# Fourteen matmuls whose result is never read, ahead of the gate logits in each routing step from the third on

## The chip, the cores and the metric

One core of a Trainium2 chip runs the whole layer in one launch. The metric is the device time of one execution in microseconds. Three runs of the kernel before are given; the profile is of one further execution.

## The reference

One layer on x of shape (2, 256, 56, 56), batch, channels, height, width, 6,272 tokens in all:

```
x = x + conv(_ln_c(x))                 # 7x7 neighbourhood attention, 8 heads of 32, then w_proj
t = tokens(x)                          # (2, 3136, 256)
t = t + ffn(_ln_t(t))                  # 8 experts, the best 2 of each token
...
gate_logits = xf @ Wg + bg
top_w, top_i = top_k(gate_logits, 2);  top_w = softmax(top_w)
for e in range(8):
    h = gelu(xf @ W1[e] + b1[e], approximate=False)
    out += w_dense[:, e:e+1] * (h @ W2[e] + b2[e])      # 256 -> 1024 -> 256
```

Everything is float32. The output has the shape of x.

## The kernel before

Five engines run programs of their own and meet at semaphores. There are three stages in a row. Stage A (to about 165 us) makes queries, keys and values and stores them in HBM; it also splits the experts' first weights into a high and a low float16 half, `w1s`, which stay in SBUF. Stage B (to about 445 us) does the attention and writes its rows, before projection, to HBM. The third, `routed_experts`, has two parts: the routing, which this change is in, and the experts.

**The routing** goes over the 49 blocks of 128 tokens in 14 steps (`STEPS_C`). `SIZES` says how many blocks a step has: 1, 2, then eleven times 4 (`GPS`), then 2. Step i does this, each engine in its own order:

- SyncE loads the attention rows and the rows of x, stores x plus attention to `out`, and in the last steps loads the second weights, all some steps ahead.
- TensorE, in one pass of its loop: `project(i+1)` (the attention's last projection of the next step: for each block a bias matmul at L1315 and two float32 matmuls at L1317), `rank(i-1)` (L1331 and L1334: how many tokens ahead of each one chose the same expert), `turn_xn(i)` (float32 transposes of the normalised rows at L1300), `turn_attention(i+2)` (transposes of attention rows, also L1300), and `gate_logits(i)` (L1345: float32 matmuls of 8 columns each into the PSUM bank `ps_g`). In the last pass `turn(0)`, the transpose of the first expert tile, stands ahead of `gate_logits`.
- VectorE: `residual(i)` (L1660 and the statistics of the normalisation), `scales(i)`, then for the step before `choose` (the two best experts from `ps_g`, and with it the semaphore `hot_ok`), `low_half` and `place` (L1709 to L1715: from the ranks to a row number for each token and choice).
- ScalarE: `roots`, `normalise`, `take_xn` (L1504: copies what `turn_xn` left in PSUM), `take_attention` (L1478), `high_half`.
- POOL: `send_rows` (L1571), an indirect DMA for each block and choice, eight in a step of four blocks. They write the normalised rows to `slots` in HBM, sorted by expert. The rows wait in a ring of six steps' buffers (`XS_RING`); who wants to write a buffer again waits until its transfers have landed.

`gate_logits(i)` waits for `xt_ok`, ScalarE's copy in `take_xn(i)`, and for `hot_ok` of the step before. `choose` waits for `gate_logits` of its step, `rank` for `choose`, `place` for `rank`, and `send_rows` for `place`. There is no wait in the program by which TensorE would wait for POOL's transfers, but for the ring.

**The experts** then take tiles of 256 rows, all of one expert but for a few of two: `up` (L1393), Gelu on ScalarE (L1551), `down` (L1407), and the weighted sum into `out` by POOL (a product at L1603, then an indirect DMA with addition at L1595). The first tiles need only the rows of the first five steps. The order of the instructions on each engine is written by hand throughout.

Of the kernel before, what the change touches and what calls it, by code (L numbers as in the profile page):

```python
# [60 lines left out]
WCH = EW // 2  # L61
MAXT = (TOKENS + ST - 1) // ST
LIST_STEP, EARLY = 4, 8
assert LIST_STEP < XS_RING
LISTED = 128 * sum(SIZES[:LIST_STEP + 1])
EARLY_MAX = LISTED // ST
# [927 lines left out]
def routed_experts(nc, x, attn, w2, b1, b2, ident16, out, slots_dram, spare, carry, w1s, w2s, keep, op):  # L994

    with ExitStack() as c:
        def sb(name, shape, dt):
            return c.enter_context(nc.sbuf_tensor(name, shape, dt))

        def sem(name):  # L1000
            return c.enter_context(nc.semaphore(name))
# [26 lines left out]
        start = sb("c_start", [1, NT], F32)  # L1028
# [11 lines left out]
        ps_a, ps_p, ps_x, ps_g, ps_r = ps[:, 0:2, :], ps[:, 2:4, :], ps[:, 4:6, :], ps[:, 6, :], ps[:, 7, :]  # L1040
# [28 lines left out]
        hot_ok = sem("c_hot_ok")  # L1069
# [11 lines left out]
        def groups(i):  # L1081
            return SIZES[i]
# [74 lines left out]
        def landed(n):  # L1157

            return sum(32 if m in halves else 16 for m in range(n % U, n + 1, U))
# [27 lines left out]
        with nc.Block() as block:  # L1187
# [108 lines left out]
            def _(pe):  # L1296
# [6 lines left out]
                def turn_attention(i):  # L1303
                    pe.wait_ge(a_in[i % 2], 16 * (i // 2 + 1))
                    if i:
                        pe.wait_ge(at_ok, i)
                    turn_rows(ps_a, a_sb[:, i % 2], groups(i), a_tr)

                def project(i):
                    pe.wait_ge(at_ok, i + 1)  # L1310
                    if i:
                        pe.wait_ge(add_ok, i)
                    for g in range(groups(i)):
                        out = ps_p[:, g // 2, (g % 2) * C:(g % 2 + 1) * C]
                        pe.matmul(out, even[:, :], b_rows[:, :], start=True, stop=False)  # L1315
                        for k in range(KC):
                            last = pe.matmul(out, at[:, k, g * 128:(g + 1) * 128], w_p[:, k, :], start=False, stop=k == KC - 1)  # L1317
                    last.then_inc(p_ok, 1)

                def turn_xn(i):  # L1320
                    pe.wait_ge(xn_ok, i + 1)
                    if i:
                        pe.wait_ge(xt_ok, i)
                    turn_rows(ps_x, xn[:, i % 2], groups(i), x_tr)

                def rank(i):
                    pe.wait_ge(hot_ok, i + 1)
                    if i:
                        pe.wait_ge(pos_ok, i)
                    n = 2 * groups(i)  # L1330
                    pe.matmul(ps_r[:, 0:(n + 1) * E], tri_sb[:, 0, :],  # L1331
                              hot[:, i % 2, 0:n + 1].rearrange("p b e -> p (b e)"), start=True, stop=False)
                    for b in range(1, n + 1):
                        last = pe.matmul(ps_r[:, b * E:(n + 1) * E], tri_sb[:, 1, :],  # L1334
                                         hot[:, i % 2, 0:n + 1 - b, :].rearrange("p b e -> p (b e)"),
                                         start=False, stop=b == n)
                    last.then_inc(rank_ok, 1)

                def gate_logits(i):
                    pe.wait_ge(xt_ok, i + 1)  # L1340
                    if i:
                        pe.wait_ge(hot_ok, i)
                    for g in range(groups(i)):
                        for k in range(KC):
                            last = pe.matmul(ps_g[:, g * E:(g + 1) * E], xt[:, k, g * 128:(g + 1) * 128], w_g[:, k, :],  # L1345
                                             start=k == 0, stop=k == KC - 1)
                    last.then_inc(g_ok, 1)

                def turn(m):

                    pe.wait_ge(rows_in[m % U], landed(m))
                    for h in range(2):
                        for q in range(4):
                            last = pe.transpose(ps_t[:, (4 * h + q) * 128:(4 * h + q + 1) * 128],
                                                xg16[:, m % U, h, q * 128:(q + 1) * 128], id_e[:, :])
                    last.then_inc(rows_tr, 1)
# [8 lines left out]
                for i in range(STEPS_C):  # L1365
                    if i + 1 < STEPS_C:
                        project(i + 1)
                    if i:
                        rank(i - 1)
                    turn_xn(i)  # L1370
                    if i + 2 < STEPS_C:
                        turn_attention(i + 2)
                    if i == STEPS_C - 1:
                        pe.wait_ge(keep_in, 32)
                        turn(0)
                    gate_logits(i)

                def up(m, e, first):
# [60 lines left out]

                pe.wait_ge(rows_ok, 1)  # L1440
                turn(1)
                pe.wait_ge(list_ok, 1)
                pe.wait_ge(add_ok, STEPS_C)
# [4 lines left out]
                for n in range(NT):  # L1448
                    if n + 1 == EARLY:
                        pe.wait_ge(list_ok, 2)  # L1450
                    if n == LOOPED - E:
                        pe.wait_ge(halves_ok, 2)
                    if LOOPED - E <= n < LOOPED:
                        of_half.append(expert_of_half(len(of_half)))
                    if n < E:
                        pe.wait_ge(w2_free, 2 * (n + 1))
                    if n + 1 == NT:
                        pe.wait_ge(gs_ok, HC)
                        down(n, n % 2, now)
                    elif n + 1 in halves:  # L1460
                        u = 2 * (n + 1 - PAIR0)
                        after = (of_half[u], of_half[u + 1])
                        up_halves(n + 1, after, now)
                        now = after
                    else:
                        e = expert(n + 1)
                        up(n + 1, e, False)
                        if n + 2 < TURNED:
                            turn(n + 2)
                        down(n, n % 2, now)  # L1470
                        now = (e, e)
# [602 lines left out]
```

## Time and profile before

| | us |
|---|---|
| median of 3 runs | 1154.57 |
| lowest and highest | 1152.88, 1155.44 |
| profiled execution, first to last instruction (its span) | 1203.5 |

The profiled execution is one that ran while every instruction and transfer was recorded; its own time is not given beside its span, and the span alone is longer than the three runs. Times in the profile are microseconds from the span's start. A row of the timeline has the start, the duration, the engine, the line of the kernel, the operation, what it writes and reads, how many were merged, and in brackets the idle time of the engine ahead of it with what ended it. "PE" is TensorE, "PEld" its weight loads, DVE is VectorE, ACT ScalarE, POOL GpSimd. Starts of matmuls are recorded, their ends are modelled, and matmuls overlap, so the time that one holds TensorE is read from start to start. A float32 matmul shows as two records, a transpose as one.

### The profile page before, as it was taken

The page shows a single profiled execution, that of the slowest core. Times are in us where ns is not written, and L with a number is a line of the kernel's source. Part 1 is how long each engine was busy: PE and PEld are TensorE (multiplying, and loading weights), DVE is VectorE, ACT ScalarE, POOL GpSimd, SP SyncE. Part 2 cuts the span into 40 slices and gives each one's busy share as a digit, 9 for nine tenths or more (in the row PEclk, how much of TensorE's full clock was granted, in tenths as well). Part 3 has the DMA queues.
Part 4 walks back from the last instruction along what each step waited for, and adds up shares of the span by engine and source line. Part 5 has one row for each costly group of instructions (what it writes and reads, how often), then busy time and mean ns, then how long its engine had stood idle before and what let it go on. Part 6 is the DMA issues. An engine that isn't in the chain of part 4 may idle for free. (4 is left out here: it accounts for less than half of the span.)

```text
span 1203.5 us, 36681 instructions
## 1 busy us (share of the span) xinstructions
PE 1081.0 (90%) x11665; PEld 947.0 (79%) x11665; DVE 734.4 (61%) x2676; ACT 748.2 (62%) x1776; POOL 722.9 (60%) x782
## 2 busy tenths in 40 slices
PE   4898879998999979777669999999999999999995
PEld 2666669898989968666557888888888888888985
DVE  7887878899889856555646754444444444444341
ACT  3666578898889855334357655555555555555862
POOL 6323356676666633655656766666666666666574
PEclk9999989999989989777769999999999999999998
DMA  6889898787878747666746745433343444353423
GB/s 178 245 245 268 235 250 206 197 204 193 201 183 207 193 108 240 222 196 210 211 153 179 164 66 74 57 52 55 52 56 56 56 50 52 52 122 56 113 33 36
DMA packets 199420, 172.22 MB, mean 143 GB/s; under 512 B 74990, under 2 KB 189470, under 8 KB 198886
## 3 DMA queue, kind: packets, MB, share of 16 engines
q1 hardware_dynamic: 158198, 127.79, 40.0%
q0 software_dynamic: 21984, 31.18, 14.9%
q10 hardware_dynamic: 19104, 11.52, 4.5%
q8 instruction: 77, 1.26, 0.4%
q14 instruction: 57, 0.47, 0.1%
HBM read 94.61 MB, written 63.58 MB: 131 GB/s over the span
## 5 line engine op out<-in xcount | busy, mean ns | idle before, releaser
L1551 ACT ACTIVATE c_xn<-ce_ps,keep_b 128x256 f16<-128x256 f32 x392 | 201.7, 515 | 216.6 <-PE ce_ps L1393 216.3
L1407 PE MATMUL ce_ps<-w2s,c_xn 128*128 x1696 | 282.1, 272 | 0.0
L1882 DVE TENSOR_TENSOR c_x<-c_xt,c_xn 128x256 f16<-128x256 f32 x424 | 183.1, 435 | 161.0 <-ACT c_xt L1551 137.2
L984 POOL TENSOR_TENSOR b_p<-b_s,b_p 128x392 f16<-128x392 f32 x196 | 178.9, 933 | 97.4 <-DVE b_p L871 85.0
L1407 PE MATMUL ce_ps<-w2s,c_x 128*128 x848 | 231.1, 273 | 0.0
L1393 PE MATMUL ce_ps<-o_a_attn,w1s 128*128 128x256 f16 x1968 | 222.2, 273 | 1.9 <-DVE c_x L1882 1.9
L1393 PEld LDWEIGHTS ce_ps<-o_a_attn,w1s 128*128 x1968 | 185.3, 98 | 32.1 <-issue 2.7
L1551 ACT ACTIVATE c_xt<-ce_ps,keep_b 128x256 f32<-128x256 f32 x392 | 204.1, 521 | 0.0
L1407 PEld LDWEIGHTS ce_ps<-w2s,c_xn 128*128 128x128 f16 x1696 | 164.1, 98 | 22.0 <-issue 0.2
L1595 POOL DMA_INDIRECT out<-c_xs,o_a_attn x90 | 146.8, 1632 | 49.2 <-issue 19.9
L930 ACT ACTIVATE b_s<-b_s,b_neg_max 128x196 f32<-128x196 f32 x392 | 159.0, 459 | 0.3 <-DVE b_neg_max L852 0.2
L1571 POOL DMA_INDIRECT slots<-c_xs,c_slot x98 | 100.9, 1030 | 96.3 <-DVE c_slot L1715 70.4
L852 DVE CUSTOM_DVE_ANT_1 b_s<-b_ps_s,bias 128x196 f32<-128x196 f32 x392 | 130.8, 358 | 25.3 <-PE b_ps_s L777 22.2
L961 ACT COPY b_pt<-b_ps_p 98x512 int32<-98x512 int32 x196 | 114.5, 584 | 34.8 <-PE b_ps_p L791 26.4
L791 PE MATMUL b_ps_p<-h_ident,b_p 128*128 128x128 f16 x1568 | 123.7, 223 | 1.2 <-POOL b_p L984 1.0
L777 PE MATMUL b_ps_s<-h_k,h_q 128*128 128x196 f16 (+1 forms) x784 | 116.8, 274 | 7.3 <-PEq L773 3.1
L1603 POOL TENSOR_SCALAR c_xs<-c_xs,e_gate 128x256 f32<-128x256 f32 x102 | 100.6, 1000 | 37.5 <-DVE c_xs L1899 35.4
L809 PE MATMUL b_ps_o<-h_v,b_pt 98*128 98x66 f16 (+1 forms) x2352 | 107.0, 195 | 16.1 <-PEq L802 16.0
L791 PEld LDWEIGHTS b_ps_p<-h_ident,b_p 128*128 128x128 f16 x1568 | 106.9, 100 | 2.5 <-POOL b_p L984 1.2
L809 PEld LDWEIGHTS b_ps_o<-h_v,b_pt 98*128 98x128 f16 x2352 | 93.2, 99 | 17.9 <-issue 17.9
L1899 DVE SCALAR_TENSOR_TENSOR c_xs<-ce_ps,o_x 128x512 f32<-128x512 f32 x49 | 33.9, 691 | 109.2 <-PE ce_ps L1407 100.2
L1407 PEld LDWEIGHTS ce_ps<-w2s,c_x 128*128 128x128 f16 x848 | 82.9, 98 | 9.1
(195 smaller groups left out, 1771.3 us busy)
## 6 DMA issues: line engine op xcount, KB each, us to landing
h_v<-v_rows SPq DMA_DIRECT2D x196, 99.5 KB
a_w_in<-in_w SPq DMA_DIRECT2D x16, 512.0 KB, 4.6
c_w_in<-in_w SPq DMA_DIRECT2D x16, 512.0 KB
v_rows<-h_v_sb SPq DMA_DIRECT2D x14, 455.0 KB, 7.7
a_x<-in_x SPq DMA_DIRECT2D x14, 448.0 KB, 6.1
qk_hi<-h_o_hi SPq DMA_DIRECT2D x14, 448.0 KB, 5.2
qk_lo<-h_o_lo SPq DMA_DIRECT2D x14, 448.0 KB, 7.4
attn<-o_a_attn ACTq DMA_DIRECT2D x192, 32.0 KB, 5.1
```

Of the source, the lines that this page charges most:

```text
L777: mm = pe.matmul(ps_s[:, j % 4, u * KEYS:(u + 1) * KEYS], q[0:rows, s, hp].rearrange("p h (q t) -> p t (h q)", t=COLS)[:, t, :], k[0:rows, ...
L791: last = pe.transpose(ps_p[:, j % 2, m * LANES:(m + 1) * LANES], p16[:, j % RING, half * K2 + u * KEYS + n * CK:][:, 0:128], id_b[:, :])
L809: last = pe.matmul(ps_o[:, n % 2, hp * PVW:hp * PVW + width], pt_sb[:, j % 4, 4 * u + 2 * half + m, :], v_st[:, t, m, at:at + width], star ...
L852: dve.tensor_tensor_reduce(out=s_sb[:, j % RING, u * KEYS:(u + 1) * KEYS].rearrange("p (r w) -> p r w", w=KCOL), in0=ps_s[:, j % 4, u * KE ...
L930: act.activation(p, p, ACT.Exp, bias=neg_max[:, j % RING, u:u + 1], scale=-1.0).then_inc(p_ok, 1)
L961: act.copy(pt_sb[:, ev % 4, :, :].rearrange("p m q -> p (m q)").bitcast(I32), ps_p[0:CK, ev % 2, :].bitcast(I32)).then_inc(pt_ok, 1)
L984: pool.tensor_tensor(p16[:, m % RING, K2:2 * K2], s_sb[:, m % RING, :], p16[:, m % RING, 0:K2], ALU.subtract).then_inc(lo_ok, 1)
L1393: mm = pe.matmul(ps_h[:, hc % 4, 0:ST], w1s[:, bass.ds(e, 1), w, a:a + 128].rearrange("p a n -> p (a n)"), rows_of_tile(m, 2 * p + k), sta ...
L1407: mm = pe.matmul(ps_y[:, s, h * C:(h + 1) * C], g[:, s, hc, h * 128:(h + 1) * 128], w2s[:, bass.ds(experts[h], 1), w, a:a + C].rearrange(" ...
L1551: last = act.activation(dst, ps_h[:, hc % 4, 0:ST], ACT.Gelu, bias=b1_sb[:, bass.ds(e * HC + hc, 1)], scale=1.0 / WSCALE)
L1595: pool.indirect_dma_start(out=out, out_offset=bass.IndirectOffsetOnAxis(ap=at_token, axis=0), in_=y_f[:, n % 4, h, :], in_offset=None, com ...
L1882: dve.tensor_tensor(g_lo[:, s, hc, :], gf[:, hc % 4, :], g_hi[:, s, hc, :], ALU.subtract).then_inc(gs_ok, 1)
```

## The change

TensorE's program gets a function `stay_warm`, called in steps 3 to 12 between the transposes and the gate logits. It waits for `hot_ok` of the step before, as `gate_logits` itself does, and issues 14 float16 matmuls of 128 by 128 weights and 512 columns, both from `w1s`, into the bank `ps_g`. The gate logits then write that bank anew from its start, so the result of the 14 is never read. Nothing else is touched.

```
+WARM_FROM, WARM = 3, 14
...
+                def stay_warm(i):
+
+                    pe.wait_ge(hot_ok, i)
+                    for _ in range(WARM):
+                        pe.matmul(ps_g[:, :], w1s[:, 0, 0, 0:128], w1s[:, 0, 0, 0:512], start=True, stop=True)
...
                     if i == STEPS_C - 1:
                         pe.wait_ge(keep_in, 32)
                         turn(0)
+                    elif i >= WARM_FROM:
+                        stay_warm(i)
                     gate_logits(i)
```

## Rows read from the trace of the kernel before

**Rows 1.** The page: its head, granted clock in 40 slices, and one group (busy, mean ns)

```profile
span 1203.5 us, 36681 instructions
...
PEclk9999989999989989777769999999999999999998
...
L1571 POOL DMA_INDIRECT slots<-c_xs,c_slot x98 | 100.9, 1030 | 96.3 <-DVE c_slot L1715 70.4
```

**Rows 2.** By stretch: length; PE, PEld, DVE, ACT, POOL busy; clock; DMA share; GB/s

```profile
455.00:484.00 29.00, 27.24 (x198) 23.34 (x199) 20.72 (x101) 17.27 (x29) 11.28 (x12) 1.00 0.79 257
485.00:605.00 120.00, 87.48 (x480) 74.25 (x478) 64.75 (x294) 47.51 (x72) 74.17 (x73) 0.74 0.66 208
640.00:1160.00 520.00, 516.81 (x4926) 453.83 (x4925) 240.97 (x593) 312.59 (x857) 349.50 (x390) 1.00 0.44 74
```

**Rows 3.** TensorE's timeline, an early routing step

```profile
470.94 0.27 PE L1315 MATMUL ce_ps<-p_b_rows,p_even 128*128 128x256 bf16 x1
...
474.84 0.20 PE L1331 MATMUL ce_ps<-c_hot,o_tri 128*128 128x72 bf16 x1
...
475.99 1.04 PE L1300 MATMUL ce_ps<-o_ident,o_a_attn 128*128 128x128 f32 x8
477.26 1.95 PE L1345 MATMUL ce_ps<-o_w_g,c_xt 128*128 128x8 f32 x16 [0.23 <-ACT c_xt L1504]
479.07 0.27 PE L1315 MATMUL ce_ps<-p_b_rows,p_even 128*128 128x256 bf16 x1
```

**Rows 4.** VectorE's and ScalarE's timeline in that step

```profile
475.26 0.23 DVE L1709 TENSOR_TENSOR c_pos<-ce_ps,carry 128x64 f32<-128x64 f32 x1 [1.13 <-PE ce_ps L1334]
...
476.19 1.01 ACT L1504 COPY c_xt<-ce_ps 128x1024 f32<-128x1024 f32 x1 [2.54 <-PE ce_ps L1300]
```

**Rows 5.** TensorE's timeline, a later routing step

```profile
547.12 0.37 PE L1315 MATMUL ce_ps<-p_b_rows,p_even 128*128 128x256 bf16 x1
...
552.33 0.20 PE L1331 MATMUL ce_ps<-c_hot,o_tri 128*128 128x72 bf16 x1
...
553.48 1.04 PE L1300 MATMUL ce_ps<-o_ident,o_a_attn 128*128 128x128 f32 x8
557.21 3.58 PE L1345 MATMUL ce_ps<-o_w_g,c_xt 128*128 128x8 f32 x16 [2.69 <-ACT c_xt L1504]
560.64 0.37 PE L1315 MATMUL ce_ps<-p_b_rows,p_even 128*128 128x256 bf16 x1
```

**Rows 6.** VectorE, ScalarE and POOL in that step

```profile
544.40 0.97 POOL L1571 DMA_INDIRECT slots<-c_xs,c_slot  x1 [3.24 <-DVE c_slot L1715]
...
553.74 0.97 POOL L1571 DMA_INDIRECT slots<-c_xs,c_slot  x1 [0.30 <-issue]
...
556.05 0.23 DVE L1709 TENSOR_TENSOR c_pos<-ce_ps,carry 128x64 f32<-128x64 f32 x1 [4.73 <-remote]
556.14 1.01 ACT L1504 COPY c_xt<-ce_ps 128x1024 f32<-128x1024 f32 x1 [5.31 <-remote]
...
557.93 0.97 POOL L1571 DMA_INDIRECT slots<-c_xs,c_slot  x1 [3.22 <-DVE c_slot L1715]
```

**Rows 7.** One line, `place` at L1709: idle time ahead of it (us, times)

```profile
  remote: 41.9, 9
  PE ce_ps L1334: 3.4, 3
```

**Rows 8.** TensorE's timeline: gate logits of steps 12 and 13

```profile
602.51 3.58 PE L1345 MATMUL ce_ps<-o_w_g,c_xt 128*128 128x8 f32 x16 [9.63 <-issue]
...
612.33 1.88 PE L1345 MATMUL ce_ps<-o_w_g,c_xt 128*128 128x8 f32 x8
```

**Rows 9.** TensorE's timeline in the experts: matmuls of 256 columns

```profile
642.98 2.78 PE L1393 MATMUL ce_ps<-c_at,w1s 128*128 128x256 f16 x24
```

**Rows 10.** POOL's timeline: its first row transfer, its first product on experts' output

```profile
461.87 1.07 POOL L1571 DMA_INDIRECT slots<-c_xs,c_slot  x1 [25.05 <-DVE c_slot L1715]
...
645.68 2.45 POOL L1603 TENSOR_SCALAR c_xs<-c_xs,e_gate 128x256 f32<-128x256 f32 x2 [2.52 <-DVE c_xs L1899]
```

## The prediction

> **What bounds the kernel now.** Four views, in this order. The page's head and its clock line say where to look: a span of 1203.5 us, and a granted TensorE clock that falls in the slices from 481 to 632 us to 0.6 or 0.7, and hardly elsewhere [rows 1]. The table by stretch says what kind of stretch that is: from 640 us TensorE is busy 516.8 of 520 us at clock 1.00, so whatever delays the start of the experts delays the end by as much. From 485 to 605 us, the later routing steps, TensorE is busy 87 of 120 us at clock 0.74, no other engine is busier, and the DMA share is 0.66. From 455 to 484 us, the first routing steps, it is busy 27.2 of 29 us at clock 1.00 [rows 2]. So this one trace has the same code in two conditions, and the third view, TensorE's instructions in order, is read once in each.
>
> An early step [rows 3], from one projection's start to the next: 470.94 to 479.07, 8.13 us. Projection 3.90 (to 474.84), ranks and turning of the normalised rows 1.15 (to 475.99), turning of the next attention rows 1.04 (to 477.03), idle 0.23, gate logits 1.81. TensorE has 0.23 us free; VectorE waits 1.13 us there for the ranks and starts 0.42 us after they begin, ScalarE waits 2.54 us for the turned rows and starts 0.20 us after TensorE has gone on to the next ones [rows 4]. TensorE is the bound.
>
> A later step [rows 5]: 547.12 to 560.64, 13.52 us. Projection 5.21 (to 552.33; part of it at half clock), ranks and turning 1.15 (to 553.48) and 1.04 (to 554.52), idle 2.69, gate logits 3.43 at half clock. Of the 5.39 us more, 2.46 are idle time ahead of the gate logits and 2.93 come from the clock.
>
> The fourth view says where that idle time is from [rows 6]. VectorE, which waits for the ranks and for nothing else, starts 3.72 us after they begin (556.05); ScalarE, which waits for the turned rows, starts 2.66 us after TensorE has gone on (556.14). The two starts lie 0.09 us apart, though eight transposes lie between what they wait for. So it is TensorE's signals that came late, together, 1.3 us after the last of POOL's row transfers of that step (554.71); the work itself was done. VectorE's place() had such a late release 9 times, for 41.9 us together, and an ordinary one 3 times, for 3.4 us [rows 7].
>
> **Is that so in an execution without the profiler?** The whole forecast hangs on this. The profiled execution's span alone is 1203.5 us and the median of the runs shown is 1154.57: 48.9 us less. Nine steps, from the gate logits at 477.26 to those at 602.51 [rows 3, 8], took 125.25 us, 13.92 each; at 8.13 they would take 73.2, which is 52.1 less. The experts' stretch can't supply the difference, as TensorE is full there. I take it that the late signals belong to the recording, and that the timed executions run these steps in about (125.25 - 48.9)/9 = 8.48 us, at full clock as in the early steps, with 0.23 + 0.35 = 0.58 us of TensorE free in each. This is inferred, and no row shows it.
>
> The Trainium skill's page "NOTIFIC — the notification-queue block", section 7.1, says of the unit that writes trace records that its internal pipeline always pushes back on its producers rather than lose a record, which would be one way for a recording to hold an engine up; that it does so here no row shows.
>
> **The change, part by part.** Nothing is removed or moved.
>
> The added wait asks for hot_ok of the step before; rank(i-1), ahead of it in the same pass, has waited for the same count. It costs nothing, and there is no cover that could go.
>
> The fillers: steps 3 to 12 take the branch (step 13 takes the other), so 10 steps with 14 matmuls of 512 columns each. At full clock 24 matmuls of 256 columns took 2.78 us from the first start to the last end [rows 9], and one alone takes 0.27 (the bias matmul of an early step, [rows 3]): (2.78 - 0.27)/23 = 0.109 each. 512 columns: 0.218, and 14 of them 3.05 us. At half clock the gate logits take 3.43 us where they take 1.81 [rows 3, 5]; by that ratio the 14 would be 5.8 us. I take 3.05, since the steps at 8 us had clock 1.00 throughout [rows 2]. Their weight loads run beside them as those of the experts do.
>
> What covers them: TensorE's free time ahead of the gate logits, ScalarE's copy included. The bounds: 0.23 us, the early step; above, the transfers. The DMA share 0.66 of 13.92 us is 9.2 us of transfers a step; were no step shorter than that, TensorE would have 9.2 - 7.90 = 1.3 us free. I take 0.58, nearer the early step, because no engine in it waits for a load [rows 3, 4]. A step pays 3.05 - 0.58 = 2.47 us (2.82 to 1.75), ten steps 24.7 (28.2 to 17.5).
>
> Who waits behind them: the gate logits, then choose(), ranks, place() and the row transfers, and on TensorE itself the next projection. The step becomes 7.90 + 3.05 = 10.95 us, TensorE full. Does anything later give it back? POOL's transfers could: 8 to a step take 10.3 us (544.40 to 554.71), longer than 8.48, and all 98 from 461.87 on end no earlier than 587 [rows 1, 6, 10]. But the ring of six slots lets POOL fall behind by some 50 us, and the first who needs it past its transfers is its product on the first experts' output, at 645.68, 33 us behind the last gate logits (612.33) [rows 8, 10]. Without the late signals those end near 565, so the product is due near 597, 10 us after POOL is free. So nothing is given back, and the 24.7 us reach the end.
>
> Sum, for the timed executions: 1154.57 + 24.7 = **1179.3 us**; by the bounds 1172 to 1183. Against the profiled execution's own 1203.5 the same sum is another: there 2.69 of the 3.05 us fall into the idle time, the gate logits get back 1.62 us if the clock holds, and POOL's transfers set the pace, so its span should move far less, by my estimate to 1180 to 1210.
>
> **The rivals.**
> A, faster. The late signals are there without the profiler, and the 48.9 us lie in the stages ahead of routing (where TensorE and VectorE are busy too, but not full). Then each later step has 2.69 us free, the fillers cost 0.36, and they keep the clock up: 1.62 at the gate logits, 1.31 at the projection. A net 2.57 us in 9 steps is 23 us: 1131. It decides from 3.05 us of free time ahead of the gate logits, less what the clock returns: from about 0.1 us when all of it returns. For it: every later step of the trace looks so. Against it: the ranks' signal follows POOL's batch, not TensorE's speed, and the 48.9 us would have no place. 12%.
> The Trainium skill's "TensorE: Matmul & The Clock Gate", section "Why this matters for your kernels", asks for no idle gaps between bursts of matmuls, because the clock drops in them; the later steps agree (clock 0.74), and by that rule alone the outcome would be this rival's 1131.
> B, no change. The late signals are there, and POOL's 10.3 us with 1.3, place() and the issue behind it set the step whatever TensorE does. The filler falls into idle time and the faster clock is waited away: 1154.6. For it: the starts on POOL, 544.40 and 557.93, keep that sum. Against it: again the 48.9 us. 12%.
> C, partly hidden. The timed steps are near 10 us, through loads beside the row transfers or because POOL's end does count: 1.3 to 2.9 us of the filler covered, 2 to 17 us paid, about 1165. For it: DMA share 0.79 already in the early steps [rows 2]. 14%.
> D, worse. The fillers run at half clock: 5.8 - 0.58, ten times, 52 us: 1207. Against it: clock 1.00 in the early steps. 4%.
>
> **How the numbers follow.** The forecast has 58%. 0.2% (2.3 us) is about what a measurement of this kernel can tell from no change. Slower: 58 + 14 + 4 = 76%. Same: 12%. Faster: 12%. The forecast's own range is 1171 to 1185. The range for 8 in 10 holds it, C, and B's time, and leaves out most of A and D: 1152 to 1187.
>
> **What would show it.** In the profile after: 140 matmuls of 512 columns, 0.218 us apart at full clock; clock near 1.00 through the routing stretch; gate logits of about 1.9 us a step; ranks still released late, after POOL's last transfer. If the steps' length hardly moves there while the timed runs are some 25 us slower, the recording is what makes the two differ. I am wrong if the timed runs are not slower: then the idle time ahead of the gate logits is real. I am wrong in size if the paid part is far from 2.5 us a step.

## The result and the profile after

The changed kernel takes 1166.45 us (median of 4 runs, 1164.9 to 1169.7); the kernel before, run beside it, 1153.72 (4 runs, 1151.69 to 1155.44). The ratio is 1.0108, 95% interval 1.008 to 1.0137: slower by about 12.5 us (9 to 16). The forecast was 24.7 us slower. The direction is right, the size is twice what was measured.

The page of the kernel after, its head and TensorE's granted clock:

```profile
span 1163.2 us, 36961 instructions
...
PEclk9999988999999998999899999999999999999998
```

The table by stretch, with the columns of [rows 2]: the later routing stretch of that group, then single gaps from the start of one step's gate logits to the start of the next one's, those that end at steps 4, 11, 12 and 13.

```profile
485.00:605.00 120.00, 114.63 (x838) 90.19 (x837) 88.06 (x370) 68.15 (x117) 92.69 (x95) 0.96 0.81 253
...
478.96:489.60 10.64, 10.64 (x76) 8.30 (x75) 6.90 (x33) 5.24 (x8) 8.39 (x8) 1.00 0.78 245
...
553.48:563.69 10.21, 10.21 (x72) 7.86 (x71) 8.19 (x33) 5.76 (x10) 7.77 (x9) 1.00 0.73 239
563.69:572.37 8.68, 8.16 (x59) 5.84 (x57) 7.33 (x33) 5.34 (x9) 6.85 (x7) 1.00 0.94 287
572.37:577.98 5.61, 3.98 (x39) 3.74 (x37) 4.87 (x28) 2.12 (x6) 4.20 (x5) 0.80 1.06 297
```

Where [rows 2] had TensorE busy 87.48 of 120 us at clock 0.74, it is now busy 114.63 at 0.96. The two windows do not hold the same work, as the last gate logits start at 577.98 here and at 612.33 there [rows 8]; from the gate logits of step 2 to those of step 13 the granted clock is 0.99 here and was 0.76 there. The filled step is 10.64 us long and TensorE is busy from its start to its end, and so it is up to step 11. Only the last two gaps have idle time again, 0.52 and 1.63 us.

TensorE's timeline in a filled step answers to [rows 3] and [rows 5]:

```profile
475.94 3.18 PE L1354 MATMUL ce_ps<-w1s 128*128 128x512 f16 x14
478.96 1.85 PE L1346 MATMUL ce_ps<-o_w_g,c_xt 128*128 128x8 f32 x16
480.66 0.27 PE L1316 MATMUL ce_ps<-p_b_rows,p_even 128*128 128x256 bf16 x1
...
489.60 1.62 PE L1346 MATMUL ce_ps<-o_w_g,c_xt 128*128 128x8 f32 x14
```

The fillers take 3.02 us (475.94 to 478.96; forecast 3.05), the gate logits 1.70 (478.96 to 480.66; forecast 1.9), the step 10.64 (489.60 less 478.96; forecast 10.95).

What place() waits for in this trace, beside [rows 7]:

```profile
  PE ce_ps L1335: 14.5, 11
```

No late release is left: the 41.9 us of "remote" in [rows 7] are gone. Was that the fillers' doing? The first experiment, the unchanged kernel recorded again, answers it.

### The profile page after: what moved, and what is told of

Read it like the earlier page. It is cut to its first block, busy times and chain, and to the rows that moved or that the text cites. A ratio compares the mean times of both kernels' runs of the same rounds, so it can differ in the third digit from the quotient of the medians.

```text
span 1163.2 us, 36961 instructions
## 1 busy us (share of the span) xinstructions
PE 1079.3 (93%) x11805; PEld 940.1 (81%) x11805; DVE 733.9 (63%) x2676; ACT 747.2 (64%) x1776; POOL 726.4 (62%) x782
## 4 chain that ended last, share of the span: by engine, by line
PE 54%; DVE 2%; ACT 2%; issue 1%; DVEq 1%; POOL 0%; DMA 0%; ACTq 0%; POOLq 0%
PE ce_ps L1416 22%; PE ce_ps L1402 20%; PE ce_ps L1318 3%; PE ce_ps L1354 2%; PE ce_ps L1434 2%; PE ce_ps L1301 2%; PE ce_ps L1346 1%; ACT c_xn L1560 1%; PE ce_ps L1316 0%; POOL out L1604 0%; ACT c_xn L1499 0%; ACT c_xt L1560 0%; DMA out<-c_xs,o_a_attn 0%; DVEq L1864 0%; DVE c_x L1891 0%
## 5 line engine op out<-in xcount | busy, mean ns | idle before, releaser
L1604 POOL DMA_INDIRECT out<-c_xs,o_a_attn x90 | 148.7, 1653 | 49.0 <-issue 19.8
```

The costliest lines, as they stand in the source:

```text
L1604: pool.indirect_dma_start(out=out, out_offset=bass.IndirectOffsetOnAxis(ap=at_token, axis=0), in_=y_f[:, n % 4, h, :], in_offset=None, com ...
```

## The experiments

Three theories are named in what was expected. Theory 1: the late signals were of the one recording, the timed steps last 8.1 to 8.5 us, and half of the 25 us is given back behind the routing. Theory 2: every timed step is longer than that, near 9.4 us, so half of each step's fillers is covered where they stand. Theory 3 was formed from the first four traces and stands with the fifth run.

This table is worked out from the starts of the gate logits in TensorE's timelines. It sums the gaps that end at the gate logits of steps 3 to 5, 6 to 9, 10, and 11 to 13 (us); step 13 has no fillers in any kernel. The gaps are rounded one by one, so a sum can be off by 0.02. "Timed" is the median; the ratio is to the kernel before in the same session (1151.3 to 1153.7 us).

| kernel | 3 to 5 | 6 to 9 | 10 | 11 to 13 | sum | timed | ratio (95%) |
|---|---|---|---|---|---|---|---|
| before, recorded again | 24.36 | 35.59 | 8.12 | 29.50 | 97.57 | 1152.24 | 1.0001 (0.9984, 1.0019) |
| the change, 14 fillers | 32.05 | 42.60 | 10.65 | 24.49 | 109.79 | 1166.45 | 1.0108 (1.008, 1.0137) |
| 7 fillers | 27.50 | 36.52 | 9.13 | 24.94 | 98.09 | 1155.36 | 1.0019 (1.0003, 1.0036) |
| 28 fillers | 41.11 | 54.68 | 13.67 | 29.11 | 138.57 | 1196.58 | 1.0377 (1.035, 1.0403) |
| 14, steps 8 to 12 alone | 24.36 | 40.09 | 10.65 | 24.50 | 99.60 | 1160.0 | 1.0059 (1.0039, 1.008) |
| 14, steps 3 to 7 alone | 32.05 | 37.81 | 8.12 | 26.17 | 104.15 | 1162.67 | 1.008 (1.0057, 1.0104) |
| 7, steps 10 to 12 alone | 24.36 | 34.45 | 9.24 | 25.37 | 93.42 | 1152.89 | 0.9981 (0.996, 1.0002) |
| w2 pieces behind routing, none | 24.36 | 34.46 | 8.12 | 21.64 | 88.58 | 1169.52 | 1.0143 (1.0116, 1.017) |
| w2 pieces behind routing, 14 | 32.05 | 42.60 | 10.65 | 23.08 | 108.38 | 1195.13 | 1.0348 (1.0321, 1.0375) |
| w2 piece ahead of place(), none | 24.36 | 36.58 | 8.12 | 25.07 | 94.13 | 1149.92 | 0.9981 (0.9961, 1.0) |
| w2 piece ahead of place(), 14 | 32.05 | 42.60 | 10.65 | 23.08 | 108.38 | 1165.84 | 1.0114 (1.0092, 1.0135) |
| w2 piece and lists ahead, none | 24.36 | 33.34 | 8.67 | 24.80 | 91.17 | 1150.26 | 0.9981 (0.9963, 0.9998) |
| w2 piece computed twice | 24.36 | 34.46 | 8.12 | 30.74 | 97.68 | 1157.76 | 1.0067 (1.0043, 1.009) |
| one register load for all pieces | 24.36 | 34.45 | 8.12 | 27.84 | 94.77 | 1152.03 | 1.0007 (0.9988, 1.0026) |

A gap is of one recording, and two recordings of one kernel can differ in the clock; the timed column is the median of 4 to 12 runs.

**1. The kernel before, recorded again.** No edit.

> The kernel before, unchanged, profiled once more. Theory 1 (late signals belong to the first recording; routing steps really take 8.1 to 8.5 us, and half of the fillers' 25 us is given back behind the routing): a span near 1152 us that fits the timed runs, no late signals, steps of 8.1 to 8.5 us between gate logits, and some 12 us of idle time on TensorE between the last gate logits and the steady experts that the changed kernel does not have. Theory 2 (the steps of the timed runs are longer, so the fillers are half covered where they stand): a span near 1152 with steps of about 9.4 us and 1.5 us of idle time ahead of the gate logits. The ratio to the kernel before is 1.00 within the noise by either.

Its page's head and what place() waits for:

```profile
span 1154.4 us, 36681 instructions
```

```profile
  PE ce_ps L1334: 7.6, 7
```

The same program, 49.1 us shorter in span than in [rows 1], and without one late release. So they were of that one recording and not of the kernel. Its table by stretch, with the columns of [rows 2], then the gaps that end at the gate logits of steps 4, 7, 10, 11, 12 and 13:

```profile
485.00:605.00 120.00, 107.97 (x807) 91.06 (x806) 93.66 (x388) 75.19 (x131) 92.30 (x96) 0.87 0.87 276
479.46:487.58 8.12, 7.89 (x62) 6.87 (x62) 6.82 (x33) 5.24 (x9) 6.29 (x7) 1.00 0.85 279
504.04:513.94 9.90, 9.67 (x61) 7.96 (x62) 8.09 (x40) 5.25 (x9) 7.46 (x9) 0.83 0.90 287
531.28:539.39 8.11, 7.89 (x61) 6.87 (x61) 6.14 (x32) 6.08 (x10) 6.28 (x7) 1.00 1.08 378
539.39:551.50 12.11, 10.44 (x57) 8.31 (x58) 8.49 (x34) 6.20 (x10) 9.06 (x11) 0.72 0.78 246
551.50:561.54 10.04, 7.38 (x43) 5.73 (x43) 8.60 (x34) 5.77 (x10) 7.61 (x9) 0.67 0.79 239
561.54:568.89 7.35, 5.71 (x38) 5.47 (x38) 5.82 (x29) 3.87 (x7) 5.92 (x5) 0.50 1.00 318
```

Four gaps, those to steps 3, 4, 5 and 10, last 8.12 us with TensorE busy 7.89 in them, also where the DMA share is 1.08: the loads do not set the step. The gap to step 7 is longer by a fall of the clock (0.83): TensorE is idle for 0.23 of its 9.90 us. The last three are long, and the clock is at half, 1.2 of 2.4 GHz, for much of them. Two timelines say why. TensorE's:

```profile
536.12 1.03 PE L1317 MATMUL ce_ps<-o_w_p,c_at 128*128 128x256 f32 x4
...
539.39 1.95 PE L1345 MATMUL ce_ps<-o_w_g,c_xt 128*128 128x8 f32 x16 [0.23 <-ACT c_xt L1504]
542.35 0.37 PE L1315 MATMUL ce_ps<-p_b_rows,p_even 128*128 128x256 bf16 x1 [1.01 <-DVE c_x L1660]
542.52 1.92 PE L1317 MATMUL ce_ps<-o_w_p,c_at 128*128 128x256 f32 x4
...
557.88 0.24 PE L1331 MATMUL ce_ps<-c_hot,o_tri 128*128 128x72 bf16 x1 [1.06 <-DVE c_hot L1700]
...
561.54 3.58 PE L1345 MATMUL ce_ps<-o_w_g,c_xt 128*128 128x8 f32 x16 [1.10 <-ACT c_xt L1504]
566.76 0.24 PE L1331 MATMUL ce_ps<-c_hot,o_tri 128*128 128x72 bf16 x1 [1.63 <-DVE c_hot L1700]
```

And VectorE's just before:

```profile
538.33 0.17 DVE L1715 CAST c_slot<-c_row_f 128x8 int32<-128x8 f32 x1
539.85 1.22 DVE L1726 SCALAR_TENSOR_TENSOR w2s<-c_w_in,w2s 128x1024 f32 x1 [1.35 <-issue]
540.99 1.22 DVE L1660 TENSOR_TENSOR c_x<-ce_ps,o_x 128x1024 f32<-128x1024 f32 x1
```

From its step 10 to step 13, VectorE's queue has one piece of the experts' second weights (w2) per step, at L1726, between place() and the residual of the next step. The piece takes 1.22 us, and VectorE was idle 1.35 us ahead of it, where its queue loads the expert's number into a register. The residual starts that much later, TensorE waits 1.01 us for it ahead of the next projection, and the projection then runs at half clock: four matmuls take 1.92 us, against 1.03 in the step before. One thing more makes the last steps differ: step 13 has two blocks in place of four, so TensorE projects two blocks in step 12 and none in step 13, while VectorE still chooses for four. TensorE then waits for the choice, 1.06 us at 557.88 and 1.63 us at 566.76; in experiment 5, without the pieces, the second of these waits is as long, 1.63 us. Theory 3 is made of this: where nothing else happens, a step lasts 8.12 us and 14 fillers cost 2.53; they come back in the last three steps, where they cover VectorE's extra work and keep the clock from falling.

**2. 7 fillers. 3. 28 fillers.**

```diff
-WARM_FROM, WARM = 3, 14
+WARM_FROM, WARM = 3, 7
...
+WARM_FROM, WARM = 3, 28
```

> 7 fillers a step where the change has 14; 1.51 us a step, 15 us in all. Theory 1 with a fixed cover of 12 us behind the routing: 0 to 3 us slower than before. Theory 2 with 1.2 to 1.5 us of idle time in each step: 0 to 3 us slower as well; the traces tell them apart, by where TensorE is idle. A plain share (no cover, but each filler cheaper than it looks): 6 us slower.

> 28 fillers a step, 6.04 us; 30.2 us more than the change has. Theory 1 and theory 2: every further filler is paid in full, 30 us over the changed kernel, 42 to 43 over the kernel before, ratio 1.037. A plain share (each filler costs half of its time): 25 us over the kernel before, ratio 1.022.

The ratios are 1.0019 (+2.2 us) and 1.0377 (+43 us, 30 more than the change). TensorE's timeline with 28, and the table by stretch for two gaps, those to steps 4 and 13:

```profile
477.85 6.21 PE L1354 MATMUL ce_ps<-w1s 128*128 128x512 f16 x28
483.89 1.29 PE L1346 MATMUL ce_ps<-o_w_g,c_xt 128*128 128x8 f32 x11
```

```profile
483.89:497.56 13.67, 13.67 (x91) 9.67 (x90) 6.93 (x32) 5.24 (x8) 7.76 (x9) 1.00 0.59 203
...
603.63:608.67 5.04, 3.18 (x39) 2.90 (x37) 3.02 (x19) 0.75 (x3) 3.85 (x4) 0.98 0.65 244
```

The full step is 9.13 us with 7 fillers, 10.65 with 14 and 13.67 with 28: over 8.12 that is 1.01, 2.53 and 5.55, so each costs some 0.216 us once the first 0.5 us is covered. The second fence also ends theory 1: the last gate logits start at 608.67 with a span of 1194.2, which leaves 585.5 us behind them. In the change it is 1163.2 - 577.98 = 585.2, in the kernel before 1154.4 - 568.89 = 585.5. Nothing is given back behind the routing.

**4. Fillers in steps 8 to 12 alone.**

```diff
-WARM_FROM, WARM = 3, 14
+WARM_FROM, WARM = 8, 14
```

> 14 fillers, but in steps 8 to 12 alone; 15.1 us in all. Theory 1, cover of 12 us behind the routing: 0 to 3 us slower than before. Theory 2, the same idle time in each step: 6.4 us slower (half of the change's 12.7). If the covered time lies in the last steps alone (loads of the second weights): less than 3 us, and the trace shows the idle time ahead of the gate logits of these steps.

Measured: 1.0059, 6.8 us (4.5 to 9.2). That is theory 2's number, but the trace isn't theory 2's: steps 8 to 10 have grown to 11.11, 10.65 and 10.65 us, and the last three gaps have shrunk to 24.50, what they are in the change. By the table the five late steps cost 2.0 us against the recording of the kernel before. That recording's own time, 1156.26 us, is the highest of its kernel's twelve (1150.4 to 1156.26), so its last steps may be longer than the usual ones. That is not shown, and a part of the difference between 2.0 and 6.8 us stays open.

**5 and 6. The pieces of the second weights moved behind the routing, without and with fillers.**

```diff
-        IN_ROUTING = 4
+        IN_ROUTING = 0
```

> The kernel before, with the four pieces of the second weights that ScalarE and VectorE convert in the last four routing steps moved behind the routing. Theory 3 (an undisturbed step lasts 8.12 us and pays 2.5 us for 14 fillers; the fillers come back in the last steps, where a piece of the second weights on VectorE, 1.22 us and 0.5 to 1.35 us ahead of it, holds up TensorE and the clock falls to half): without the pieces the three last gaps between gate logits, 12.11, 10.04 and 7.35 us in the repeated profile of the kernel before, become 8.1 to 9, 8.1 to 9 and 5.6 to 7. Theory 2 (every step is lengthened alike by the loads beside it): they stay within 1 us of what they were. The whole time may go either way, since the pieces come later for the first experts: 1146 to 1165 us under both.

> The same with the 14 fillers of the change; to be read against the kernel with the pieces moved and no fillers. Theory 3: the cover in the last steps is gone, so the fillers cost 20 us (18 to 25) instead of 12.7. Theory 2: 12.7 us (10 to 15), as in the change.

The table by stretch without fillers, the gaps to steps 10 to 13:

```profile
526.40:534.52 8.12, 7.89 (x61) 6.87 (x61) 6.99 (x33) 5.24 (x9) 6.29 (x7) 1.00 0.85 262
534.52:542.64 8.12, 7.46 (x57) 6.44 (x57) 6.89 (x33) 5.25 (x9) 6.29 (x7) 1.00 0.64 210
542.64:550.43 7.79, 6.69 (x43) 5.66 (x43) 7.08 (x35) 4.82 (x9) 6.11 (x6) 0.78 0.83 249
550.43:556.16 5.73, 4.09 (x38) 3.85 (x38) 4.27 (x26) 2.82 (x6) 4.46 (x4) 0.66 0.99 308
```

With the pieces gone the last three gaps fall from 29.50 to 21.64 us, to 8.12, 7.79 and 5.73. With that the fillers have little left to cover: they add 19.8 us to the routing (108.38 against 88.58), where the change added 12.2 (109.79 against 97.57), and 25.6 us to the timed runs (1195.13 against 1169.52). Theory 3 said 20 (18 to 25), theory 2 12.7. So 7.6 us of what the fillers covered in the routing goes with the pieces. Not all does: even without them, the two steps with fillers among the last three gaps cost 1.4 us (23.08 against 21.64), where two steps without other trouble cost 5.1, as TensorE has fewer blocks there and is busy 6.69 of 7.79 and 4.09 of 5.73 us. Nor is it VectorE's part alone that moves: the same edit moves the pieces' loads on SyncE and ScalarE's half of the work. The timed difference is some 6 us more than the routing's. In these two recordings the time from the last gate logits to the end is 607.6 and 616.4 us, 8.8 apart, with the pieces now in it; the second is of the slowest of its six runs, and this was not followed up. The time without fillers, 1169.52, is above the 1146 to 1165 us that both theories were given: behind the routing the pieces cost 22 us (607.6 against 585.5).

**7 and 8. Fillers in the early five steps, and seven in the last three.**

```diff
-                    elif i >= WARM_FROM:
+                    elif WARM_FROM <= i < 8:
```

```diff
-WARM_FROM, WARM = 3, 14
+WARM_FROM, WARM = 10, 7
```

> 14 fillers in steps 3 to 7 alone. Theory 3: the gaps of these steps go from 8.12 to 10.65 us and the last three gaps stay long (over 9, over 9 and over 6.5 us), so it costs 8 to 12 us. Theory 2: half of the 15 us is covered, about 6 us (4 to 7.5).

> 7 fillers in steps 10 to 12 alone. Theory 3: the three last gaps become those of the kernel with 7 fillers everywhere, 8.90, 8.95 and 7.09 us in place of 12.11, 10.04 and 7.35, for 1.0 us in the gap before: 3.5 us less than before by the two profiles, 1 to 4 us less in the timed runs (ratio 0.9965 to 0.999). Theory 2: 3 times 0.2 us, no change that can be measured (ratio 0.9995 to 1.002).

The early five cost 9.2 us (6.6 to 12), inside theory 3's 8 to 12 and not theory 2's 4 to 7.5. The table by stretch, the gaps to steps 10 to 13:

```profile
540.95:549.07 8.12, 7.89 (x61) 6.87 (x61) 6.12 (x32) 6.08 (x10) 6.28 (x7) 1.00 1.08 389
549.07:558.46 9.39, 7.94 (x58) 6.51 (x58) 7.99 (x33) 6.21 (x10) 7.27 (x7) 1.00 0.82 261
558.46:567.89 9.43, 7.21 (x43) 5.60 (x43) 8.01 (x34) 5.77 (x10) 7.30 (x8) 0.82 0.78 243
567.89:575.23 7.34, 5.70 (x37) 5.46 (x37) 6.54 (x29) 3.87 (x7) 5.61 (x6) 0.50 0.99 305
```

The filled steps are 10.65 us and the last three gaps stay long, as theory 3 said. Their code is that of the kernel before, and here they take 26.17 us, 3.3 less than in its recording: the clock was at 1.00 in the gap to step 11, where it was granted 0.72 there. So of the 7.9 us between 29.50 and the 21.64 without the pieces, 3.3 can come and go with the clock while the pieces stay, and 4.5 are left for the pieces. Whether the 3.3 are chance or due to the filled steps ahead, these two recordings don't tell. Seven fillers in the last three steps give 0.9981 (0.996 to 1.0002), inside what theory 3 expected and not told from no change, which theory 2 expected. Their last gap is 5.61, as in the change, but the gap to step 12 is 10.63 us, where 8.95 was expected: TensorE waits 1.89 us there and the seven fillers themselves run at half clock, 3.05 us instead of 1.67:

```profile
548.08 1.67 PE L1354 MATMUL ce_ps<-w1s 128*128 128x512 f16 x7
...
555.49 0.21 PE L1332 MATMUL ce_ps<-c_hot,o_tri 128*128 128x72 bf16 x1 [1.89 <-DVE c_hot L1709]
...
557.33 3.05 PE L1354 MATMUL ce_ps<-w1s 128*128 128x512 f16 x7
```

**9 and 10. VectorE's piece ahead of place(), without and with fillers.**

```diff
                         low_half(i - 1)
+                        for p in parts[i - 1]:
+                            low_w2(p)
                         place(i - 1)
...
-                    if i:
-                        for p in parts[i - 1]:
-                            low_w2(p)
```

> The kernel before, with VectorE's piece of the second weights put ahead of the placing of the rows, no longer directly ahead of the residual. Theory 3 in its first form (in the last steps VectorE is full: 9.4 us of work and register loads a step, whatever their order): the last gaps stay at 9.4, 9.4 and 7.3 us or more, no change (0 to -1.5 us). In its second form (VectorE has room, and the piece only stands in the way of the residual): the gaps fall towards 8.1, 8.1 and 5.7, 4 to 5 us less.

> The changed kernel, 14 fillers in each step from the third on, with VectorE's piece of the second weights put ahead of the placing of the rows as well. Theory 3: the steps with fillers stay at 10.65 us, since VectorE's work lies beside the fillers wherever it stands, so this takes what the changed kernel takes, 1164 to 1168 us; against the same order without fillers (1149.9 us) the fillers then cost 14 to 18 us, more than the 12.7 us of the change, since less is left for them to cover. Theory 2: 12.7 us, as in the change (1162.6 us).

The table by stretch without fillers, the gaps to steps 11, 12 and 13, and with fillers, those to 12 and 13:

```profile
538.25:546.40 8.15, 7.49 (x57) 6.47 (x58) 7.52 (x31) 6.20 (x10) 6.38 (x6) 1.00 0.83 264
546.40:555.97 9.57, 7.30 (x44) 5.72 (x44) 8.82 (x37) 5.78 (x10) 7.44 (x8) 0.66 0.89 281
555.97:563.32 7.35, 5.71 (x38) 5.47 (x38) 5.16 (x24) 3.76 (x7) 5.61 (x6) 0.50 0.83 277
```

```profile
565.07:572.89 7.82, 7.82 (x58) 5.86 (x57) 6.07 (x27) 5.22 (x9) 5.99 (x7) 1.00 0.98 309
572.89:577.94 5.05, 3.19 (x38) 2.91 (x36) 4.00 (x22) 2.12 (x6) 3.83 (x5) 1.00 0.84 284
```

The gap to step 11 is as short as an undisturbed one though the piece is in it, as the second form of theory 3 has it; the next two stay long and at half clock. (The 36.58 us of steps 6 to 9 have two gaps with a fall of the clock, to steps 7 and 9.) Timed: 0.9981, about 2 us less, between the two forms and just not told from no change. With fillers the kernel takes 1165.84 us, so they now cost 15.9 us (1165.84 less 1149.92, from two sessions): more than 12.7, as theory 3 said, and not the 1162.6 of theory 2.

**11 and 12. The piece computed twice; one register load for all four pieces.**

```diff
                     dve.wait_ge(w2_hi, p + 1)
+                    if p < IN_ROUTING:
+                        link(dve.scalar_tensor_tensor(w2_part(1, p, e), w_in[:, p % 2], WSCALE, w2_part(0, p, e), ALU.mult, ALU.subtract))
                     dve.scalar_tensor_tensor(w2_part(1, p, e), w_in[:, p % 2], WSCALE, w2_part(0, p, e), ALU.mult, ALU.subtract
```

```diff
+                early_order = []
+
                 def low_w2(p):
-                    e = dve.value_load(w2_order[0:1, p // 2:p // 2 + 1], min_val=0, max_val=E - 1)
+                    if p == 0:
+                        early_order.extend(dve.value_load(w2_order[0:1, q:q + 1], min_val=0, max_val=E - 1)
+                                           for q in range(IN_ROUTING // 2))
+                    if p < IN_ROUTING:
+                        e = early_order[p // 2]
+                    else:
+                        e = dve.value_load(w2_order[0:1, p // 2:p // 2 + 1], min_val=0, max_val=E - 1)
```

> The kernel before, with each of the four pieces of the second weights computed twice on VectorE in the routing steps (1.22 us more and a wait on its own result, some 1.3 to 1.5 us a piece). Theory 3 with a full VectorE: the three last gaps grow by that much each, 4 to 6 us more in all. Second form: under 3 us. Theory 2 (TensorE and the loads set these steps): no change.

> The kernel before, with VectorE's register loads for the four pieces (0.5 to 1.35 us of idle VectorE ahead of each) made once for all, at the first. Theory 3 with a full VectorE: the last two or three gaps fall by 0.7 to 1 us each, 1.5 to 3 us less in all (1150 to 1151.5 us). Second form and theory 2: under 1 us.

Twice costs 7.7 us (5.0 to 10.4) in the timed runs, where the first form said 4 to 6, the second under 3 and theory 2 nothing: what is added to VectorE here is paid, at least in full. Its recording shows less, 30.74 us in the last three gaps against 29.50 in the recording of the kernel before, and 4.6 more than the 26.17 of experiment 7. In the one with a single register load, VectorE's idle time ahead of the pieces is gone and the last three gaps are 1.66 us shorter (27.84 against 29.50), but the timed runs show nothing, where 1.5 to 3 us were expected: a miss for the first form. So one of these two runs speaks for each form.

**13. The piece and the tile lists ahead of place().** VectorE makes the lists of the early tiles in four of the middle steps, at the same place in its queue as the pieces. The edit takes both from behind place(); the lists then come one step later, and the last two of them change places.

```diff
                         low_half(i - 1)
+                        for p in parts[i - 1]:
+                            low_w2(p)
+                        if i == LIST_STEP + 2:
+                            early_tiles()
+                        if i == LIST_STEP + 3:
+                            early_experts()
+                        if i == LIST_STEP + 4:
+                            order_w2()
+                        if i == LIST_STEP + 5:
+                            rows_of(0, EARLY)
                         place(i - 1)
...
```

> The kernel before, with VectorE's pieces of the second weights and its early tile lists (steps 5 to 8) put ahead of the placing of the rows. Theory 3 in its second form (what stands directly ahead of the residual holds up TensorE's next step): the gaps of 8.35, 8.7, 8.6 and 8.8 us fall towards 8.15 us, and with them 1 to 2 us more than the 1.4 us that the pieces alone gave: 1146.5 to 1150 us, ratio 0.995 to 0.9985. First form (VectorE is full in these steps whatever the order): as with the pieces alone, 1150 us, ratio 0.998 to 1.

The table by stretch, the gaps to steps 6, 7, 10 and 12:

```profile
494.01:502.13 8.12, 7.89 (x62) 6.88 (x62) 7.30 (x37) 5.24 (x9) 6.29 (x7) 1.00 0.93 289
502.13:510.25 8.12, 7.89 (x62) 6.88 (x62) 7.28 (x39) 5.24 (x9) 6.56 (x6) 1.00 0.94 300
...
527.34:536.01 8.67, 8.19 (x61) 6.92 (x61) 7.96 (x35) 6.20 (x10) 6.84 (x7) 1.00 1.06 358
...
544.57:553.48 8.91, 5.55 (x44) 4.52 (x44) 8.19 (x36) 5.78 (x10) 7.08 (x7) 0.96 0.89 282
```

Two of the lengthened middle gaps are back at 8.12, but the gap to step 10 is now lengthened, to 8.67. Steps 6 to 10 together take 42.0 us, against 42.6 in the recordings of the old order in which the clock did not fall there. The routing is 6.4 us shorter than in the recording of the kernel before (91.17 against 97.57), 4.7 of it in the last three gaps. Timed it is 0.9981 (0.9963 to 0.9998), about 2 us faster, the same ratio as with the pieces alone. It lies in the ranges of both forms. The gap to step 12 shows the limit of moving work about: VectorE is busy 8.19 of 8.91 us, TensorE 5.55. How much of the cover is VectorE's order and how much its load the runs don't settle: the order alone brings single gaps down to 8.12 and 8.15, and yet the double piece is paid.

## Why the prediction was right and wrong

**Right: the timed executions have no late signals.** The forecast hung on this, against rivals A (1131 us) and B (1154.6). The second recording of the same kernel has none, with a span of 1154.4 and a time of 1156.26 us, like the timed runs'. Rival A's sum, made on the trace's own idle time, had the wrong sign. That recording as such delays signals is not borne out, as no later recording shows it; what held up the first one stays open. Nor did all of the 48.9 us belong to the nine steps: there the second recording is 43.2 us shorter (82.08 us, 479.46 to 561.54, against 125.25), and 5.7 us lie behind the last gate logits (591.2 against 585.5 us), where the prediction allowed none. So these steps take 9.12 us on average and not 8.48.

**Right: the fillers' price; near, partly by luck: what an undisturbed step pays.** The price is 3.02 us for 14 against 3.05, at full clock. A step without other trouble pays 2.53 us against 2.47, but it lasts 8.12 and not 8.48, and its cover is not the 0.23 + 0.35 us of free time that was given: it is 0.23 of free time, and 0.26 by which the rest of the step is shorter when TensorE never stops (8.12 - 0.23 = 7.89 against 10.65 - 3.02 = 7.63; of these, the gate logits give 0.11).

**Right: nothing is given back behind the routing,** 585.2 to 585.5 us in the change, with 28 fillers, and before.

**Wrong: the step in which "ten steps" pay alike.** The term mis-sized is the cover, 0.58 us in each of ten steps with bounds from 0.23 to 1.3. It was read from an early step, and the ten are of three kinds. By the timed runs ten steps' fillers of 30.2 us cost 12.5, so on average 1.8 us of a step's fillers is covered, above the upper bound. Against the second recording of the kernel before:

- Steps 3 to 5 and 10: forecast 9.9, found 10.2 us (7.69 + 2.53).
- Steps 6 to 9: forecast 9.9, found 7.0. VectorE's tile lists lengthen them to 8.35 us and more (the last experiment shows it for steps 6 and 7), and in one the clock falls.
- Steps 11 to 13: forecast 4.9, found 5.0 us *less* than before. The kernel before loses time there to VectorE's second-weight pieces, to waits for VectorE's choice where TensorE has fewer blocks, and, beside these waits, to the clock; the fillers cover these, and even step 13, which has none, is 1.74 us shorter.

The sum is 12.2 us for two single recordings, where the timed runs give 12.5 (9 to 16). That these agree so well is partly luck: the two recorded executions took 1156.26 and 1165.01 us, only 8.75 apart, since the second reached the gate logits of step 2 some 3.1 us earlier, and against the 26.17 us of experiment 7 the last three gaps would be 1.7 us less and not 5.0. The forecast of 24.7 us exceeds this sum by 12.5, of which 9.9 lie in the last three gaps and 2.9 in steps 6 to 9. The pair with the pieces moved away shows the larger part of the cause: there the fillers cost 19.8 us of routing, 7.6 more. How the rest of the cover divides between the lighter steps, the tile lists and the clock stays open. The profile of before had VectorE's queue with the pieces in it; the argument looked at TensorE, and took the late steps' excess for late signals throughout, so that a slower kind of step could not be seen under them.

**Wrong: the profile after.** "Ranks still released late" and a span of 1180 to 1210 supposed that every recording would show the late signals. The span is 1163.2.

**The rivals.** C's time, about 1165, is what came, but not by its mechanisms. The loads do not set the step (8.11 us at DMA share 1.08), and POOL's end is not felt behind the routing; the covering work was on VectorE, which no rival named. D's half clock did not come: filled steps run at 1.00.

The Trainium skill's "TensorE: Matmul & The Clock Gate", section "Why this matters for your kernels", asks that longer idle gaps between bursts of matmuls be avoided, because the clock drops after them; the prediction named it without the word longer. The clock agrees as far as gaps go: from the gate logits of step 2 to those of step 13 it is 0.99 with the fillers, and was 0.88 and 0.76 in the two recordings before. The time did not follow: a step with 0.23 us of gap had full clock without fillers too, and filling it cost 2.53 us. Less was paid only in the steps where VectorE's work, the clock or TensorE's fewer blocks left more to cover. Where the measurement differs is that the clock also fell without a longer gap: to 0.83 in the gap to step 7 of the second recording, with TensorE never idle for more than 0.23 us at a time there.

## What to carry to other kernels

When a profiled span lies far above the timed median, as 1203.5 does here, record the kernel again before costing anything on its idle time. Then cost an edit that repeats in a loop step by step: look in each step at what the other engines' queues hold besides, since a cover read from an ordinary step is wrong for those that carry extra work. Filling a busy engine is paid in full, 0.216 us for each filler past the first 0.5 us. Reordering the work behind a wait gave 0.2% here at most, and moving that work out of the routing made the kernel 1.4% slower.

## What the runs showed of the hardware

- Two recordings of one program differ by 49 us of span and in whether TensorE's signals come late: 9 late releases and 41.9 us on one line against none. None of the fourteen recordings that came after the first has one on that line.
- TensorE's clock fell to half in a step where it was busy nearly throughout: in the kernel before, the four preceding gaps have it busy 7.9 of 8.1 us three times and then 8.05 of 8.35, at 1.00, and the gap to step 7 was then granted 0.83. Of the eight recordings with no filler in steps 3 to 7, three have that gap at 9.9 to 10.0 us (before, 14 fillers in steps 8 to 12, piece ahead of place()), four at 8.7, and one, with the lists moved, at 8.12. In the filled steps in which TensorE was never idle it was 1.00; in one with a wait of 1.89 us, with 7 fillers in the last three steps, it was 0.84. What decides between executions stays open.
- The register load ahead of a piece left VectorE idle for 1.35 us at its worst, and with all loads made at the first piece no idle time is left ahead of the pieces in the last three gaps.
